# First expert rows fetched one block a group, weight remainders shared out anew, one copy moved ahead on ScalarE

## The chip, the cores and the metric

The kernel runs on one core of one Trainium2 chip. The metric is device time in microseconds (us), the median of several runs. The profile is of one execution; its times count from the start of the span, the first to the last instruction. PE is TensorE, DVE is VectorE, ACT is ScalarE, POOL is GpSimd, SP is SyncE.

## The reference, cut to what matters

Tokens (128 x 128) are turned into positions, and positions into rows of a table. Then come one attention layer with 16 heads of 16 and one mixture of eight experts (six of them picked per row) with a shared one, each on a normalised input and added to it.

```python
h = take(table, positions(x))                      # 128 x 128 rows of 256
n = layernorm(h)
q, k, v = split(n @ in_proj.T + in_bias)           # 16 heads of 16, over the first axis
h = h + (softmax(q k^T / 4) v) @ out_proj.T + out_bias
n = layernorm(h)
s = softmax(n @ router)                            # 8 experts, the best 6 by s
y = sum_e s_e * ((silu(n @ wg_e) * (n @ wu_e)) @ wd_e)  + shared expert
h = h + y
```

A column b of the batch has at most b + 2 different rows, since there are that many positions and the table has 129 of use. So the kernel works on 8384 compact rows in place of 16384, and copies them out at the end.

## The kernel before, in words

One Block has five streams, one for each engine, written out by hand; semaphores tie them together. There is no scheduler: the order on each engine is the order in the code, and a wait holds back everything behind it on its engine.

The work has two parts. The first, up to about 111 us, makes the attention's result in transposed form (`ctxT`) and prepares weights. The second is a loop over 22 chunks of 384 compact rows (`every_chunk(chunk)`) that does projection, normalisation, router and experts in products of two halves each (`split3`: high x high, high x remainder, remainder x high).

In the first part the 128 columns are worked off in 16 blocks of 8, called g. Blocks 0 to 6 are small ones. Blocks 7 to 15 (G1 is 7, NG is 16) go like this:

- `cv[:, g % 2]`, the values times the counts of the columns, is filled by ACT (five of eight columns, `cv_part`, L977) and by POOL (three of eight, L1526). The buffer has two halves, so the filling for block g waits until PE has done block g - 2 (semaphore unit_ps). Three instructions of POOL make one block.
- PE multiplies in four units q of 8 matmuls (L823). Ahead of block g it waits for both fillings (cv_act, cv_pool). Between the units it does the transposes (L690) of block g - 1.
- DVE divides each unit by its sums (L1316, after the reciprocal L1295), and ACT copies the transposes into `ctxT` (L1031, `columns_out`).
- Near the end of block 14 PE does `project(0, 0, t)` for t = 0, 1, 2 in between: behind units 14.2 and 14.3 and behind unit 15.0 (L703 to L705 on wo_hi, ctx_hi). These are the first products of the second part. They wait for ctx_high(0) of ACT (L1014) and ctx_low(0) of POOL (L1500).

Beside this the weights are split into a rounded half and a remainder. ACT writes the rounded halves (`weights_high`, L999 to L1008: wo, wdn in two pieces, then wgu in four, the last four behind `columns_out` of blocks 7 to 10). The remainders are DVE's (`weights_low(i)` for i = 0 to 10, L1244 to L1256, at the places in the table LOWS, keyed by block and unit) and, for four of the ten pieces of wgu, POOL's (L1532, semaphore split_pool). In DVE's stream i = 0 is wo and wr, 1 to 4 are wdn, 5 to 10 are wgu.

POOL also issues the gathers of embedding rows (`fetch_rows`, L1486 to L1488): one copy of indices and then three indirect DMAs, one for each 128 rows, into ctxT for the first chunk. Raw weights lie in parts of ctxT's memory, so these DMAs wait for split_dve and split_pool.

`last_key` (PE) makes a transposed vector in PSUM, and ACT copies it to ET129 (L1035, semaphore etk_sb). PE's sums over the heads (L675) wait for that copy.

The names in the order and trace rows: region is a shared buffer (cv, rden, ctxn and others), vals the values, small and special small ones, ctxT also holds raw weights.

Of the kernel before, what the change touches and what calls it, by code (L numbers as in the profile page):

```python
# [21 lines left out]
ACT = mybir.ActivationFunctionType  # L22
# [7 lines left out]
P = 128  # L30
# [135 lines left out]
def tower(nc, x, table, consts, rows_of, w_qk, w_v, b_qk, b_v, b_o, w_ffn, out):  # L166
    ctx = ExitStack()
    with ctx:
# [727 lines left out]
        def _(act):  # L896
# [65 lines left out]
            def small_columns_out(g):  # L962
                for n, (gg, b0, b1) in enumerate(SMALL):
                    if gg == g:
                        w = OFFSET[b1] - OFFSET[b0]
                        act.wait_ge(trs_ps, n + 1)
                        A(ctxT[:, :, OFFSET[b0]:OFFSET[b1]], bank[6 + n % 2].rearrange("p (k c) -> p k c", k=K)[:, :, 0:w],
                          ACT.Copy).then_inc(trs_out, 1)

            def cv_part(g, lo, hi):  # L970
                if g == G1 + 1:
                    act.wait_ge(us_ps, 4 * G1)
                if g == G1 + 2:
                    act.wait_ge(count_sb, 3)
                after(act, unit_ps, QUADS * (g - 1 - G1))
                for i in range(lo, hi):
                    last = A(cv[:, g % 2, i, :], v, ACT.Copy, scale=count[:, GB * g + i:GB * g + i + 1])  # L977
                if hi == 5:
                    last.then_inc(cv_act, 1)

            for g in range(G1):
                if g + 2 < G1:
                    cv_small_whole(g + 2)
                if g == 1:
                    act.wait_ge(q129_max, 1)
                    A(ETk, bank[0][0:H, D:D + P], ACT.Copy).then_inc(etk_sb, 1)
                    A(E129, bank[0][0:H, HW:HW + NPOS], ACT.Exp, bias=qmax).then_inc(q129_exp, 1)
                if g == G1 - 2:
                    act.wait_ge(count_sb, 1)
                    act.wait_ge(vb_sb, 1)  # L990
                    cv_part(G1, 0, 5)
                if g < G1 - 1:
                    small_columns_out(g)

            def weights_high(i):

                if i == 0:
                    act.wait_ge(ld_o, 16)
                    A(wo_hi[:, :], raw_o, ACT.Copy).then_inc(split_act, 1)  # L999
                    A(wr[:, :, 0, :], raw_r, ACT.Copy).then_inc(split_act, 1)  # L1000
                elif i < 3:
                    act.wait_ge(ld_dn, 16 * LOADS)
                    n = FB * D // 2
                    A(wdn_hi[:, n * (i - 1):n * i], raw_dn[:, n * (i - 1):n * i], ACT.Copy).then_inc(split_act, 1)
                else:
                    part_of, at = (i - 3) // 2, HALF // 2 * ((i - 3) % 2)
                    act.wait_ge(ld_gu[part_of], 16 * LOADS)
                    A(wgu_hi[:, part_of * HALF + at:part_of * HALF + at + HALF // 2], raw_gu[part_of][:, at:at + HALF // 2],  # L1008
                      ACT.Copy).then_inc(split_act, 1)
# [6 lines left out]
            def columns_out(g):  # L1016

                if g == G1:
                    act.wait_ge(count_ps, 2)
                if g == 8:  # L1020
                    act.wait_ge(split_dve, 2)
                if g == 9:
                    act.wait_ge(split_dve, 6)
                if g == 12:
                    act.wait_ge(split_dve, 12)
                    act.wait_ge(split_pool, 4)
                for n, (gg, b0, b1) in enumerate(BATCHES):
                    if gg == g:
                        for k in range(K):
                            act.wait_ge(tr_ps[k], n + 1)  # L1030
                            A(ctxT[:, k, OFFSET[b0]:OFFSET[b1]], bank[6 + k][:, 0:OFFSET[b1] - OFFSET[b0]], ACT.Copy).then_inc(tr_out, 1)  # L1031
                            yield

            act.wait_ge(etk_ps, 1)
            A(ET129[:, :], bank[1][:, P:P + H], ACT.Copy).then_inc(etk_sb, 1)  # L1035
            cv_part(G1 + 1, 0, 5)
            weights_high(0)
            weights_high(1)
            small_columns_out(G1 - 1)
            weights_high(2)  # L1040
            for g in range(G1, NG - 1):
                slot = 0
                for _ in columns_out(g):
# [68 lines left out]
        def _(dve):  # L1112
# [119 lines left out]
            def specials():  # L1232
                dve.wait_ge(q129_exp, 1)
                V.tensor_scalar(Ed, keep[0:H, C_ID:C_ID + H], E129[:, P:P + 1], None, ALU.mult)
                dve.wait_ge(vb_sb, 1)
                link(V.tensor_scalar(cVb, cVb, c129, None, ALU.mult))
                V.tensor_tensor(Vdiag, cVb, diag, ALU.mult).then_inc(special_sb, 1)
# [53 lines left out]
            def sums_inverse(g):  # L1291
                if g == NG - 1:
# [2 lines left out]
                V.reciprocal(rden[:, g % 2, :].rearrange("p (h b) -> p h b", b=GB),  # L1295
                             den[:, :, GB * g:GB * (g + 1)]).then_inc(rden_ready, 1)

            LOWS = {(7, 3): (0,), (8, 0): (1,), (8, 2): (2,), (8, 3): (3,), (9, 0): (4,), (9, 2): (5,), (9, 3): (6,),
                    (10, 2): (7,), (10, 3): (8,), (11, 2): (9,), (11, 3): (10,)}
            dve.wait_ge(ld_keep, 16)  # L1300
            specials()
            dve.wait_ge(den_ps, 1)
            dve.wait_ge(more_ps, 1)
            sums_inverse(G1)
            V.tensor_copy(den_more, bank[0][:, 0:H]).then_inc(more_sb, 1)
            for g in range(G1, NG):
                dve.wait_ge(rden_ready, g + 1 - G1)
                for q in range(QUADS):
                    u = QUADS * (g - G1) + q
                    dve.wait_ge(unit_ps, u + 1)  # L1310
                    if q == 0 and g == G1 + 1:
                        dve.wait_ge(trs_ps, len(SMALL))
                    if q == 0 and g >= G1 + 2:
                        for k in range(K):
                            dve.wait_ge(tr_ps[k], sum(gg <= g - 2 for gg, _, _ in BATCHES))
                    V.tensor_tensor(  # L1316
                        ctxn[:, g % 2, :, q * 4 * HD:(q + 1) * 4 * HD].rearrange("p b (h d) -> p h b d", h=4),
                        bank[4 + u % 2].rearrange("p (h b d) -> p h b d", h=4, b=GB),
                        rden[:, g % 2, q * 4 * GB:(q + 1) * 4 * GB].rearrange("p (h b) -> p h b", h=4).unsqueeze(3)
                        .to_broadcast([P, 4, GB, HD]), ALU.mult).then_inc(unit_norm, 1)  # L1320
                    if g < NG - 1 and q == (0 if g == NG - 2 else 1):
                        sums_inverse(g + 1)
                    for i in LOWS.get((g, q), ()):
                        weights_low(i)
                    if g == NG - 1 and q == 0:
                        residual(0, 0, 0)
                        residual(0, 0, 1)
                    if g == NG - 1 and q == 1:
                        residual(0, 0, 2)
                        variance(0)  # L1330
                    if g == NG - 1 and q == 2:
                        normalise(0, 0)

            dve.wait_ge(last_ps, 1)
# [129 lines left out]
        def _(pool):  # L1464
# [32 lines left out]
            def ctx_low(c):  # L1497
                after(pool, ctxhi_done, c + 1)
                n = rows_in(c)
                G.tensor_tensor(ctx_lo[:, :, 0:n], ctxT[:, :, bass.ds(c * C, n)], ctx_hi[:, :, 0:n].bitcast(F32), ALU.subtract).then_inc(ctxlo_done, 1)  # L1500
# [18 lines left out]
            for g in range(G1, NG):  # L1519
                if g == G1 + 1:  # L1520
                    pool.wait_ge(us_ps, 4 * G1)
                if g == G1 + 2:
                    pool.wait_ge(count_sb, 3)
                after(pool, unit_ps, QUADS * (g - 1 - G1))
                for i in range(5, GB):
                    last = G.tensor_scalar(cv[:, g % 2, i, :], v, count[:, GB * g + i:GB * g + i + 1], None, ALU.mult)  # L1526
                last.then_inc(cv_pool, 1)
                if 10 <= g < 14:
                    part_of, at = (g - 10) // 2, PIECE * (3 + g % 2)
                    to = part_of * HALF + at  # L1530
                    pool.wait_ge(split_act, 6 + 2 * part_of)
                    G.tensor_tensor(wgu_lo[:, to:to + PIECE], raw_gu[part_of][:, at:at + PIECE], wgu_hi[:, to:to + PIECE].bitcast(F32),  # L1532
                                    ALU.subtract).then_inc(split_pool, 1)
                if g == 12:
                    pool.wait_ge(ld_rows, 16)
                    pool.wait_ge(split_pool, 2)
                    pool.wait_ge(split_dve, 9)
                    for t in range(CT):
                        fetch_rows(0, 0)(t)
                if g == NG - 2:  # L1540
                    ctx_low(0)

            inverse_std(0)
            pool.wait_ge(last_ps, 1)
# [86 lines left out]
```

## Time and profile before

| what | us |
|---|---|
| time, median of 3 runs (lowest, highest) | 884.04 (882.98, 885.63) |
| the profiled execution's own time | 884.53 |
| its span | 882.3 |
| time outside the span | 2.2 |
| PE busy | 871.1 (99%) |
| first part, up to the first product of the experts | 111.0 |
| of it, PE idle from 76.89 | 5.3 |
| second part, 110.97 to 882.30 | 771.3, PE busy 768.6 |

A profile of this kernel is to be read from PE, which has almost no idle time. What can be saved outside of fewer matmuls is the little idle time that is left, and time at the lower granted clock. So the waits of PE are read first, then the timeline of the engine that released it. A matmul's duration in a row covers its way through the array, so that durations of neighbours overlap; the spacing of starts is what counts.

### The profile page before, as it was taken

The page shows a single profiled execution, that of the slowest core. Times are in us where ns is not written, and L with a number is a line of the kernel's source. Part 1 is how long each engine was busy: PE and PEld are TensorE (multiplying, and loading weights), DVE is VectorE, ACT ScalarE, POOL GpSimd, SP SyncE. Part 2 cuts the span into 40 slices and gives each one's busy share as a digit, 9 for nine tenths or more (in the row PEclk, how much of TensorE's full clock was granted, in tenths as well). Part 3 has the DMA queues.
Part 4 walks back from the last instruction along what each step waited for, and adds up shares of the span by engine and source line. Part 5 has one row for each costly group of instructions (what it writes and reads, how often), then busy time and mean ns, then how long its engine had stood idle before and what let it go on. Part 6 is the DMA issues. An engine that isn't in the chain of part 4 may idle for free.

```text
span 882.3 us, 17983 instructions
## 1 busy us (share of the span) xinstructions
PE 871.1 (99%) x6379; PEld 847.5 (96%) x6379; DVE 680.1 (77%) x1707; ACT 323.8 (37%) x723; POOL 534.6 (61%) x575
## 2 busy tenths in 40 slices
PE   9997999999999999999999999999999999999998
PEld 6897899999999999999999999999999999999998
DVE  6785577787887877878778778787787787787875
ACT  5765533333333233333333333323323323333232
POOL 4858254665666656656566566666665666666644
PEclk9998999999999999999999999999999999999999
DMA  3600010222222221221221212212212122122222
GB/s 123 181 1 19 7 30 19 49 87 72 55 86 54 67 90 36 85 79 49 84 72 56 84 41 81 83 44 84 72 55 85 42 84 79 49 84 66 57 70 78
DMA packets 25628, 58.30 MB, mean 66 GB/s; under 512 B 4866, under 2 KB 14596, under 8 KB 25540
## 3 DMA queue, kind: packets, MB, share of 16 engines
q0 software_dynamic: 9312, 25.44, 10.9%
q1 hardware_dynamic: 15364, 30.66, 9.7%
q10 hardware_dynamic: 864, 1.05, 0.4%
q8 instruction: 52, 0.85, 0.4%
q14 instruction: 36, 0.29, 0.1%
HBM read 31.96 MB, written 25.17 MB: 65 GB/s over the span
## 4 chain that ended last, share of the span: by engine, by line
PE 98%; issue 1%; ACT 1%; DVE 0%; POOL 0%; DVEq 0%; POOLq 0%
PE psum L704 28%; PE psum L703 28%; PE psum L705 28%; PE psum L823 4%; PE psum L735 2%; PE psum L690 1%; PE psum L745 1%; PE psum L497 1%; PE psum L747 1%; PE psum L651 1%; PE psum L635 1%; PE psum L675 0%; PE psum L516 0%; PE psum L596 0%; PE psum L806 0%
## 5 line engine op out<-in xcount | busy, mean ns | idle before, releaser
L1567 POOL TENSOR_TENSOR hid_lo<-region,hid_hi 128x384 fp32r<-128x384 f32 (+1 forms) x220 | 222.1, 1010 | 234.5 <-ACT hid_hi L1075 234.0
L703 PE MATMUL psum<-xT_hi,wgu_hi 128*128 128x384 f32 (+1 forms) x880 | 294.6, 335 | 0.0
L704 PE MATMUL psum<-xT_lo,wgu_hi 128*128 128x384 f32 (+1 forms) x880 | 294.1, 334 | 0.0
L705 PE MATMUL psum<-xT_hi,wgu_lo 128*128 128x384 f32 (+1 forms) x880 | 294.0, 334 | 0.0
L1075 ACT ACTIVATE hid_hi<-region 128x384 fp32r<-128x384 f32 (+1 forms) x220 | 115.0, 523 | 391.5 <-DVE region L1392 391.5
L703 PE MATMUL psum<-wdn_hi,hid_hi 128*128 128x256 f32 x660 | 190.7, 289 | 0.0
L705 PE MATMUL psum<-wdn_hi,hid_lo 128*128 128x256 f32 x660 | 185.8, 282 | 0.0
L704 PE MATMUL psum<-wdn_lo,hid_hi 128*128 128x256 f32 x660 | 185.6, 281 | 0.0
L703 PEld LDWEIGHTS psum<-xT_hi,wgu_hi 128*128 128x128 f32 x880 | 165.7, 188 | 0.3 <-ACT ctxT L1031 0.3
L704 PEld LDWEIGHTS psum<-xT_lo,wgu_hi 128*128 128x128 f32 x880 | 165.7, 188 | 0.0
L705 PEld LDWEIGHTS psum<-xT_hi,wgu_lo 128*128 128x128 f32 x880 | 165.2, 188 | 0.0
L1392 DVE TENSOR_TENSOR region<-psum,region 128x384 f32<-128x384 f32 (+1 forms) x220 | 121.3, 551 | 47.2 <-PE psum L705 43.4
L1070 ACT ACTIVATE region<-psum 128x384 f32<-128x384 f32 (+1 forms) x220 | 106.9, 486 | 117.6 <-PE psum L705 117.6
L1559 POOL DMA_INDIRECT region<-compact_rows,out_idx x125 | 122.5, 980 | 33.5 <-POOL out_idx L1555 16.5
L1404 DVE SCALAR_TENSOR_TENSOR region<-psum,small,region 128x256 f32<-128x256 f32 x264 | 125.6, 476 | 21.0 <-PE psum L705 18.8
L1406 DVE SCALAR_TENSOR_TENSOR region<-psum,small,region 128x256 f32<-128x256 f32 x264 | 127.8, 484 | 9.4
L703 PEld LDWEIGHTS psum<-wdn_hi,hid_hi 128*128 128x128 f32 x660 | 124.4, 188 | 1.9 <-issue 0.2
L704 PEld LDWEIGHTS psum<-wdn_lo,hid_hi 128*128 128x128 f32 x660 | 124.9, 189 | 0.0
L705 PEld LDWEIGHTS psum<-wdn_hi,hid_lo 128*128 128x128 f32 x660 | 124.7, 189 | 0.0
L1488 POOL DMA_INDIRECT region<-biased_rows,table_idx x66 | 66.1, 1002 | 24.5 <-POOL table_idx L1486 17.4
L1287 DVE TENSOR_TENSOR xT_lo<-psum,xT_hi 128x256 fp32r<-128x256 f32 x66 | 27.8, 424 | 54.5 <-ACT xT_hi L1058 54.4
L823 PE MATMUL psum<-region 128*128 128x128 f32 x288 | 41.4, 291 | 5.8 <-issue 5.3
(195 smaller groups left out, 1002.4 us busy)
## 6 DMA issues: line engine op xcount, KB each, us to landing
out<-region SPq DMA_DIRECT2D x20, 768.0 KB, 3.3
compact_rows<-region SPq DMA_DIRECT2D x21, 256.0 KB, 2.1
ctxT<-in_w_ffn SPq DMA_DIRECT2D x12, 320.0 KB, 3.9
compact_rows<-region SPq DMA_DIRECT2D x21, 128.0 KB, 1.7
region<-compact_rows,out_idx POOLq DMA_INDIRECT x125, 3.3
region<-biased_rows,table_idx POOLq DMA_INDIRECT x66
out<-region SPq DMA_DIRECT2D x1, 640.0 KB, 2.9
region<-in_w_qk ACTq DMA_DIRECT2D x1, 512.0 KB, 6.5
```

Of the source, the lines that this page charges most:

```text
L703: mm(o, lhs[0], rhs[0], start=start, stop=False)
L704: mm(o, lhs[0], rhs[1], start=False, stop=False)
L705: return mm(o, lhs[1], rhs[0], start=False, stop=stop)
L823: last = mm(o, ET[:, h, :], cv[:, g % 2, :, h * HD:(h + 1) * HD], start=whole or i == 0, stop=whole or i == 3, skip_group_check=not whole)
L1070: A(sg[:, j % 2, 0:rows_in(c)], bank[2 * (j % 2)][:, 0:rows_in(c)], ACT.Silu).then_inc(silu_done, 1)
L1075: A(hid_hi[:, (10 * par + j) % 4, 0:rows_in(c)], hid[:, j % 2, 0:rows_in(c)], ACT.Copy).then_inc(hhi_done, 1)
L1392: V.tensor_tensor(hid[:, j % 2, 0:n_rows], bank[2 * (j % 2) + 1][:, 0:n_rows], sg[:, j % 2, 0:n_rows], ALU.mult).then_inc(hid_done, 1)
L1404: V.scalar_tensor_tensor(a, b[:, 0:D], w[:, 2 * p:2 * p + 1], a, ALU.mult, ALU.add).then_inc(acc_half, 1)
L1406: V.scalar_tensor_tensor(a, b[:, D:2 * D], w[:, 2 * p + 1:2 * p + 2], a, ALU.mult, ALU.add).then_inc(acc_done, 1)
L1488: G.indirect_dma_start(out=(emb_first if first_chunk(c) else emb[:, par])[:, t, :], out_offset=None, in_=biased_dram[:, :], in_offset=bass ...
L1559: G.indirect_dma_start(out=gath[:, par, i, :], out_offset=None, in_=rows_dram[0:(m + 1) * C, :], in_offset=bass.IndirectOffsetOnAxis(ap=ou ...
L1567: G.tensor_tensor(hid_lo[:, slot, 0:n], hid[:, j % 2, 0:n], hid_hi[:, slot, 0:n].bitcast(F32), ALU.subtract).then_inc(hlo_done, 1)
```

## The change

Four things change, all in the first part. PE's and SP's streams stay as they are.

- ACT: the copy into ET129 goes from behind the two column copies of block 5 to ahead of them. Behind them `weights_high(0)`, `(1)` and `(2)` now stand around `cv_part(8)`, and `small_columns_out(6)` last.
- DVE: remainders 0, 1 and 2 go ahead of the sums' inverse of block 7. The other eight are spread over blocks 7 to 12 at fewer places a block. A wait for split_pool 4 is new ahead of normalise(0, 0).
- POOL: the four pieces of wgu go from blocks 10 to 13 to blocks 10, 11, 14 and 15. The three gathers of chunk 0, together in block 12 before, come one each behind the products of blocks 12, 13 and 14. `ctx_low(0)` goes from behind block 14's work to behind block 15's.
- The waits in `columns_out` follow: fewer pieces are awaited at 12, the rest at 14 and 15.

```diff
@@ ACT
                     cv_part(G1, 0, 5)
+                    act.wait_ge(etk_ps, 1)
+                    A(ET129[:, :], bank[1][:, P:P + H], ACT.Copy).then_inc(etk_sb, 1)
...
                 if g == 12:
                     act.wait_ge(split_dve, 12)
+                    act.wait_ge(split_pool, 2)
+                if g == 14:
+                    act.wait_ge(split_pool, 3)
+                if g == 15:
                     act.wait_ge(split_pool, 4)
...
-            act.wait_ge(etk_ps, 1)
-            A(ET129[:, :], bank[1][:, P:P + H], ACT.Copy).then_inc(etk_sb, 1)
-            cv_part(G1 + 1, 0, 5)
             weights_high(0)
             weights_high(1)
+            cv_part(G1 + 1, 0, 5)
+            weights_high(2)
             small_columns_out(G1 - 1)
-            weights_high(2)
@@ DVE
-            LOWS = {(7, 3): (0,), (8, 0): (1,), (8, 2): (2,), (8, 3): (3,), (9, 0): (4,), (9, 2): (5,), (9, 3): (6,),
-                    (10, 2): (7,), (10, 3): (8,), (11, 2): (9,), (11, 3): (10,)}
+            LOWS = {(7, 3): (3,), (8, 1): (4,), (9, 0): (5,), (9, 2): (6,), (10, 1): (7,), (11, 0): (8,), (11, 2): (9,), (12, 1): (10,)}
             dve.wait_ge(ld_keep, 16)
             specials()
+            for i in range(3):
+                weights_low(i)
...
                     if g == NG - 1 and q == 2:
+                        dve.wait_ge(split_pool, 4)
                         normalise(0, 0)
@@ POOL
-                if 10 <= g < 14:
-                    part_of, at = (g - 10) // 2, PIECE * (3 + g % 2)
+                if g in (10, 11, 14, 15):
+                    part_of, at = g // 12, PIECE * (3 + g % 2)
...
                     pool.wait_ge(split_dve, 9)
-                    for t in range(CT):
-                        fetch_rows(0, 0)(t)
-                if g == NG - 2:
-                    ctx_low(0)
+                if 12 <= g < 12 + CT:
+                    fetch_rows(0, 0)(g - 12)
+            ctx_low(0)
```

On POOL, from the values of block 12 to the end of the blocks; before (`TENSOR_SCALAR ... x3` is one block's filling, wgu_lo a remainder, table_idx the indices, DMA a gather):

```order
L1526 TENSOR_SCALAR region<-vals 128x256 x3
L1532 TENSOR_TENSOR wgu_lo<-ctxT,wgu_hi 128x512
L1486 COPY table_idx<-rows_sb 128x3
L1488 DMA ctxT<-biased_rows,table_idx 128x256 x3
L1526 TENSOR_SCALAR region<-vals 128x256 x3
L1532 TENSOR_TENSOR wgu_lo<-ctxT,wgu_hi 128x512
L1526 TENSOR_SCALAR region<-vals 128x256 x3
L1500 TENSOR_TENSOR ctx_lo<-ctxT,ctx_hi 128x768
L1526 TENSOR_SCALAR region<-vals 128x256 x3
```

and now:

```order
L1532 TENSOR_SCALAR region<-vals 128x256 x3
L1492 COPY table_idx<-rows_sb 128x3
L1494 DMA ctxT<-biased_rows,table_idx 128x256
L1532 TENSOR_SCALAR region<-vals 128x256 x3
L1494 DMA ctxT<-biased_rows,table_idx 128x256
L1532 TENSOR_SCALAR region<-vals 128x256 x3
L1538 TENSOR_TENSOR wgu_lo<-ctxT,wgu_hi 128x512
L1494 DMA ctxT<-biased_rows,table_idx 128x256
L1532 TENSOR_SCALAR region<-vals 128x256 x3
L1538 TENSOR_TENSOR wgu_lo<-ctxT,wgu_hi 128x512
L1506 TENSOR_TENSOR ctx_lo<-ctxT,ctx_hi 128x768
```

Between the fillings of blocks 12 and 13 stood a remainder, the index copy and three gathers, and now the index copy and one gather; ctx_lo stood ahead of block 15's filling and is now two instructions behind it.

On ACT, from the filling of block 7 to the transposes of block 6; before (`vals 128x256 x5` is a filling, `ctxT<-psum` a column copy, ET the copy into ET129):

```order
L977 ACTIVATE region<-vals 128x256 x5
L967 ACTIVATE ctxT<-psum 128x2x220
L967 ACTIVATE ctxT<-psum 128x2x144
L1035 ACTIVATE ET<-psum 128x16
L977 ACTIVATE region<-vals 128x256 x5
L999 ACTIVATE wo_hi<-ctxT 128x512
L1000 ACTIVATE wr<-ctxT 128x2x8
L1004 ACTIVATE wdn_hi<-ctxT 128x1280
L967 ACTIVATE ctxT<-psum 128x2x206
```

and now:

```order
L977 ACTIVATE region<-vals 128x256 x5
L993 ACTIVATE ET<-psum 128x16
L967 ACTIVATE ctxT<-psum 128x2x220
L967 ACTIVATE ctxT<-psum 128x2x144
L1001 ACTIVATE wo_hi<-ctxT 128x512
L1002 ACTIVATE wr<-ctxT 128x2x8
L1006 ACTIVATE wdn_hi<-ctxT 128x1280
L977 ACTIVATE region<-vals 128x256 x5
L1006 ACTIVATE wdn_hi<-ctxT 128x1280
L967 ACTIVATE ctxT<-psum 128x2x206
```

ET stands directly behind block 7's filling, and the filling of block 8 has gone behind three weight copies.

## Rows read from the trace of the kernel before

**Rows 1.** The page: busy time of each engine, share of the span, instructions.

```profile
PE 871.1 (99%) x6379; PEld 847.5 (96%) x6379; DVE 680.1 (77%) x1707; ACT 323.8 (37%) x723; POOL 534.6 (61%) x575
```

**Rows 2.** Waits of PE over the span: who waited for whom, us, times, longest.

```profile
PE psum L823 <- issue: 5.3, 1, 5.3
...
PE psum L675 <- ACT ET L1035: 0.8, 1, 0.8
```

**Rows 3.** Stretches, one PE block each, then the loop: length, busy (x) by engine, PEclk, DMA share, GB/s.

```profile
55.66:61.04 5.38, 5.16 (x50) 4.84 (x49) 5.38 (x9) 4.62 (x11) 3.81 (x3) 1.00 0.00 0
61.04:66.64 5.60, 5.30 (x49) 4.99 (x49) 5.60 (x8) 4.52 (x11) 4.70 (x5) 1.00 0.00 0
66.64:71.71 5.07, 5.07 (x51) 4.99 (x49) 4.99 (x8) 4.63 (x11) 4.61 (x4) 1.00 0.01 3
71.71:76.89 5.18, 5.18 (x51) 4.99 (x48) 4.38 (x8) 4.64 (x10) 3.12 (x3) 1.00 0.00 0
76.89:82.20 5.31, 0.00 (x0) 0.03 (x1) 0.47 (x1) 1.14 (x2) 4.73 (x6) 0.94 0.23 74
82.20:90.30 8.10, 8.10 (x49) 8.10 (x49) 3.10 (x5) 3.50 (x8) 5.73 (x6) 0.62 0.01 2
...
110.97:882.30 771.33, 768.60 (x5227) 758.68 (x5226) 605.39 (x1552) 254.57 (x551) 469.59 (x493) 1.00 0.21 66
```

**Rows 4.** Timeline of POOL, 55 to 93 us: start, length, instruction, idle before.

```profile
55.86 3.81 POOL L1526 TENSOR_SCALAR region<-vals 128x256 f32<-128x256 f32 x3 [2.09 <-PE psum L823]
61.94 1.27 POOL L1532 TENSOR_TENSOR wgu_lo<-ctxT,wgu_hi 128x512 fp32r<-128x512 f32 x1 [2.27 <-ACT wgu_hi L1008]
63.19 3.16 POOL L1526 TENSOR_SCALAR region<-vals 128x256 f32<-128x256 f32 x3
...
72.79 1.78 POOL L1532 TENSOR_TENSOR wgu_lo<-ctxT,wgu_hi 128x512 fp32r<-128x512 f32 x1 [1.54 <-ACT wgu_hi L1008]
74.52 0.18 POOL L1486 COPY table_idx<-rows_sb 128x3 uint32<-128x3 uint32 x1
75.62 1.20 POOL L1488 DMA_INDIRECT ctxT<-biased_rows,table_idx  x1 [0.92 <-POOL table_idx L1486]
...
78.39 0.95 POOL L1488 DMA_INDIRECT ctxT<-biased_rows,table_idx  x1 [0.31 <-issue]
79.38 2.73 POOL L1526 TENSOR_SCALAR region<-vals 128x256 f32<-128x256 f32 x3
82.08 1.25 POOL L1532 TENSOR_TENSOR wgu_lo<-ctxT,wgu_hi 128x512 fp32r<-128x512 f32 x1
...
86.01 1.81 POOL L1500 TENSOR_TENSOR ctx_lo<-ctxT,ctx_hi 128x768 fp32r<-128x768 f32 x1
90.20 2.72 POOL L1526 TENSOR_SCALAR region<-vals 128x256 f32<-128x256 f32 x3 [2.37 <-PE psum L823]
```

**Rows 5.** Timeline of PE around the start of block 14 and the first projection.

```profile
90.30 1.07 PE L823 MATMUL psum<-region 128*128 128x128 f32 x8
...
93.70 0.36 PE L703 MATMUL psum<-wo_hi,ctx_hi 128*128 128x256 f32 x1
```

**Rows 6.** TensorE's granted clock by microsecond: length, busy PE, PEclk, DMA share, GB/s.

```profile
81.00:82.00 1.00, 0.00 (x0) 0.79 0.00 0
...
88.00:89.00 1.00, 1.00 (x10) 0.80 0.00 0
```

**Rows 7.** Timeline of ACT: the copy for the sums and the second piece of wgu_hi.

```profile
41.18 0.19 ACT L1035 ACTIVATE ET<-psum 128x16 f32<-128x16 f32 x1
...
60.60 1.26 ACT L1008 ACTIVATE wgu_hi<-ctxT 128x1280 fp32r<-128x1280 f32 x1
```

**Rows 8.** Timeline of DVE: the sums' inverse, a remainder of wdn, one beside POOL's.

```profile
45.70 0.96 DVE L1295 RECIPROCAL region<-psum 128x128 f32<-128x128 f32 x1 [3.66 <-PE psum L678]
...
52.17 0.82 DVE L1250 TENSOR_TENSOR wdn_lo<-ctxT,wdn_hi 128x640 fp32r<-128x640 f32 x1
...
62.01 1.75 DVE L1256 TENSOR_TENSOR wgu_lo<-ctxT,wgu_hi 128x512 fp32r<-128x512 f32 x1
```

## The prediction

> **What bounds the kernel now.** I read the page first [rows 1]: PE is busy for 871.1 of 882.3 us and nothing else is near it. So time can only come from PE's idle spots, from the granted clock, or from fewer matmuls, and the change leaves PE's stream as it was. The waits of PE come next [rows 2]. Over the whole span there are two that this change can touch: 5.3 us once, with no releaser named, and 0.8 us behind ACT's copy into ET129. The stretches by block [rows 3] show where the 5.3 us lie: between blocks 12 and 13, from 76.89 to 82.20, with PE at zero and POOL busy for 4.73 of 5.31 us. The loop behind 110.97 has PE busy for 768.60 of 771.33 us and the change does not enter it, so I count it as it stands, at 771.3.
>
> The timeline of POOL [rows 4] names the releaser. Block 13 needs POOL's filling of cv. POOL had done its remainder at 74.57, then copied indices and issued three gathers, one after the other, until 79.34, and only then filled cv, from 79.38 for 2.73 us, to 82.11. PE started at 82.20, 0.09 us later. So the gathers stood between two fillings, and before them the remainder at 72.79 had itself waited 1.54 us for ACT's last wgu_hi.
>
> The stop has a second price. Block 13 took 8.10 us at a mean granted clock of 0.62, where blocks 11 and 12 of nearly the same work took 5.07 and 5.18 us at 1.00 [rows 3]. The clock fell in the microsecond from 81 and came back in that from 88 [rows 6], so it went down to the lower level, 1.2 GHz, only more than 4.1 us after PE's last matmul. Taking 5.15 us as block 13's length at the full clock, the low clock cost 2.95 us. The two together are 5.31 + 2.95 = 8.26 us.
>
> **The copy into ET129.** Before it starts at 41.18 [rows 7], behind two column copies, and PE waits 0.77 us for it. Now it follows block 7's filling and is ready about 0.8 us earlier, when PE ends its transposes. So the wait goes, at most 0.8 us and at least nothing if the sums then wait for another engine. I take 0.77. The column copies move back by one short instruction (0.19 us), and nobody waits for them for several us.
>
> ACT's filling of block 8 goes behind weight copies of together some 2 us. It is wanted only when block 8 begins on PE near 50 us, and even 2 us later it ends by 45.5. That costs nothing.
>
> **Remainders 0 to 2 ahead of the sums' inverse.** DVE sat idle for 3.66 us before that inverse at 45.70 [rows 8]. The three cost 0.7 + 0.2 + 2 x 0.82 = 2.5 us, from the same kind of rows. They have to wait for ACT's copies, the last of which now ends near 43.2, so they end near 44.9, and the inverse would start at 45.70 - 0.77 = 44.93. It fits by nothing to spare. If it is 0.5 us late, PE's third unit of block 7 has about that much room. From nothing to 0.5 us, I take nothing.
>
> **Blocks 8 to 12 on DVE.** DVE was full in blocks 9 and 10 (5.38 of 5.38 and 5.60 of 5.60 us), which took 0.31 and 0.53 us more than block 11's 5.07 [rows 3]. With at most two remainders a block, part of that 0.84 us goes. But at (8, 1), (10, 1) and (12, 1) a remainder now stands with the reciprocal in one gap, and PE may wait for the next unit's division: up to 0.82 us of remainder each. From 0.84 won to 1 us lost. It matters little, since POOL is next to be late, as follows; I take nothing.
>
> **POOL, one row of work without a gap.** Its chain begins when ACT's second wgu_hi ends, before at 61.86 [rows 7], now some 0.5 us earlier: 61.4. From there, with spacings of [rows 4]:
>
> - block 10's remainder 1.25, block 11's filling 3.13, block 11's remainder 1.25, block 12's filling 3.13: 8.76;
> - indices and the first gather, 74.52 to 76.82: 2.30;
> - block 13's filling 2.70, which ends at 61.4 + 13.8 = 75.2;
> - the second gather 1.26 (0.31 and 0.95), block 14's filling 2.70, remainder 1.25, third gather 1.26;
> - block 15's filling 2.70, remainder 1.25, and ctx_low 1.81.
>
> Together 26.0 us, which is 87.4. The unhindered durations are low where DVE works on its own remainders at the same time: a remainder on POOL took 1.78 us in place of 1.25 at 72.79, a filling 3.16 in place of 2.73, and an issue 1.20 in place of 0.95. Two remainders, one filling and two issues at those values add 2.0 us; the DVE remainders are few by then, so I add 0.5: 87.9. The earliest is 87.0 (chain start 0.9 us earlier), the latest 89.6.
>
> The trace shows this pair: 1.78 us when a remainder of DVE ran at 72.7, 1.25 us at 82.08 when DVE only divided out of PSUM [rows 4], and DVE's own took 1.75 us beside POOL's [rows 8]. The Trainium skill (GPSIMD Engine Reference, "Key points") says the same of its cause, that POOL shares its SBUF interfaces with VectorE and contends with VectorE instructions that have two SBUF inputs. By that rule the pieces moved to blocks 14 and 15 are cheap, since no DVE remainder is left there; without it they would be costed like the one at 72.79 and the sum would be 1.1 us more, inside the bounds above.
>
> **Where the wait goes.** Block 13's filling ends at 75.2 to 75.9 and PE, 0.77 us ahead of before, ends block 12 at about 76.1. So PE goes straight on, and ends block 13 at 81.25. The new late item is ctx_low(0). PE wants it for the first projection, 3.40 us into block 14 (90.30 to 93.70 [rows 5]), so at 84.65. Before, it was done at 87.8, long ahead of 93.70. Now it stands behind block 15's filling and remainder, and block 15's filling cannot start before PE leaves block 13 (before it started at 90.20, 0.10 us ahead of block 14). Even with no backlog on POOL that is 2.70 + 1.25 + 1.81 = 5.8 us after block 14's start against 3.4. So a wait of at least 2.4 us is built in. By the chain ctx_low ends at 87.9, PE starts the projection at 88.0 and waits about 3.3 us there. Queued behind it on PE are the rest of block 14, block 15 and the loop; everything shifts by what this start shifts.
>
> The sum: 93.70 - 88.0 = 5.7 us. The other way round: 5.31 + 2.95 + 0.77 won, 3.3 given back, 5.7. What follows the projection is unchanged and PE-bound: the new waits for split_pool 3 and 4 and DVE's for 4 are met by about 86, before block 15 begins, and the third gather is issued near 82 and read by DVE some 10 us later. Against the profiled execution's own 884.53 this is 878.8. That execution lies 0.5 us above the median of 884.04.
>
> **Rival 1: the clock falls in the new wait.** The clock is at 1.2 GHz for some time and costs again 2.95 us, as in block 13: 878.8 + 2.95 = 881.8. Against it: before, PE stood for over 4.1 us at the full clock [rows 6], and the new wait is 3.3 us. For it: that is a single observation, and with contention the wait is up to 5 us. The Trainium skill (TensorE: Matmul & The Clock Gate, "The HAM clock gate") has an idle stretch take the full clock away and says that the moment varies from run to run. 14%.
>
> **Rival 2: POOL is slower throughout, and the kernel with it.** If sharing memory access with DVE holds every filling of blocks 11 to 15 at 3.81 us, as at 55.86 [rows 4], and every remainder at 1.78, the chain is 5 x 3.81 + 4 x 1.78 + 4.8 for the gathers + 1.8 = 32.8 us, ctx_low ends at 94.2, and after some 9 us of idle time the clock surely falls: 94.3 + 2.95 against 93.70, so 3.5 us slower, 888.1. It decides from the point where the chain is 2.9 us longer than mine and the clock falls too. Against it: the fillings at 79.38 and 90.20 took 2.73 and 2.72 us, with DVE dividing. 3%.
>
> **Rival 3: the 5.3 us are not POOL's.** No releaser is named, and something else might hold block 13. Then only the copy's 0.8 us comes, and the new wait of ctx_low costs up to 3: about 884 to 886. Against it stands the 0.09 us between the filling's end and PE's start. 3%.
>
> **How the numbers follow.** My case has 80%, and its own range is 93.70 less 87.1 and 89.7, so 6.6 and 4.0 us saved: 877.9 to 880.5. The range for 8 in 10 also reaches to rival 1 and is opened by half a microsecond below for an earlier DVE: 877.4 to 882.0. A change of 0.3% (2.7 us) is about what a measurement of this kernel can tell from none; faster by that means below 881.4. All of my case lies there. Rival 1 lies just above, so within 0.3%. Rival 2 is slower by more, rival 3 within or slower. That gives 0.80 faster, 0.16 the same, 0.04 slower.
>
> **What would show it.** In the profile of the changed kernel: no wait of PE ahead of the sums or at most 0.1 us; no idle time between blocks 12 and 13 beyond 0.8 us; block 13 near 5.15 us at clock 1.00; POOL without a gap over 1 us from 61 to 88; a wait of PE of 2.4 to 4 us ahead of the first projection, in block 14, with ctx_low as releaser, ending near 88; the loop 771.3 us. I am wrong if the clock drops at that wait, if block 13 still waits over 2 us for POOL, or if the loop's length changes.

## The result, and the profile after

The changed kernel takes 878.80 us (median of 4, 877.49 to 879.13) against 883.86 before (median of 4, 882.98 to 885.63): a ratio of 0.9937, 95% interval 0.9925 to 0.9949. It is faster by 5.1 us, and the forecast was 878.8. The profiled execution took 878.59, its span is 876.8 us. That the number fits to the tenth is partly luck; two of its terms missed, in opposite directions, as shown below.

The waits of PE over the span, changed kernel (who waited for whom, us in total, times, longest), which answer to [rows 2]:

```profile
PE psum L703 <- POOL ctx_lo L1506: 2.5, 1, 2.5
...
PE psum L823 <- POOL region L1532: 0.5, 1, 0.5
```

The 5.3 us ahead of block 13 and the 0.8 us behind ACT's copy are both gone. In their place stand 2.5 us ahead of the first projection, with ctx_low as releaser, and 0.5 us ahead of block 11.

The stretches of the changed kernel (length, busy time and count of PE, PEld, DVE, ACT and POOL, granted clock, DMA share, GB/s): blocks 11 and 12, block 13, block 14 up to its third unit, the wait, what follows, the loop. The last row starts 0.07 us ahead of the first expert product (105.38). They answer to [rows 3].

```profile
64.93:69.90 4.97, 4.97 (x48) 4.97 (x49) 4.05 (x7) 4.14 (x11) 4.34 (x5) 1.00 0.00 0
69.90:75.20 5.30, 5.18 (x52) 5.02 (x49) 4.33 (x8) 4.76 (x11) 4.80 (x5) 1.00 0.08 25
75.20:80.34 5.14, 5.14 (x48) 5.14 (x49) 3.40 (x6) 4.44 (x10) 4.94 (x6) 1.00 0.10 29
80.34:83.99 3.65, 3.65 (x34) 3.46 (x32) 2.81 (x5) 3.42 (x7) 3.61 (x5) 1.00 0.16 36
83.99:86.48 2.49, 0.00 (x2) 0.03 (x1) 0.69 (x1) 1.00 (x3) 2.34 (x2) 1.00 0.00 0
86.48:91.26 4.78, 4.78 (x28) 4.78 (x29) 0.69 (x1) 0.94 (x2) 0.00 (x0) 0.64 0.00 0
...
105.31:876.80 771.49, 768.69 (x5228) 758.68 (x5226) 605.91 (x1552) 254.73 (x552) 470.62 (x493) 1.00 0.21 66
```

Block 13 now takes 5.14 us at the full clock, where it took 8.10. The wait of 2.49 us follows, with POOL busy for 2.34 of it, and then a stretch at a mean clock of 0.64. The loop is as long as before.

The timeline of POOL in the changed kernel (start, length, instruction, idle before), which answers to [rows 4]:

```profile
60.49 1.28 POOL L1538 TENSOR_TENSOR wgu_lo<-ctxT,wgu_hi 128x512 fp32r<-128x512 f32 x1 [3.50 <-ACT wgu_hi L1010]
61.74 3.09 POOL L1532 TENSOR_SCALAR region<-vals 128x256 f32<-128x256 f32 x3
64.80 1.27 POOL L1538 TENSOR_TENSOR wgu_lo<-ctxT,wgu_hi 128x512 fp32r<-128x512 f32 x1
66.05 3.08 POOL L1532 TENSOR_SCALAR region<-vals 128x256 f32<-128x256 f32 x3
69.09 0.18 POOL L1492 COPY table_idx<-rows_sb 128x3 uint32<-128x3 uint32 x1
70.18 1.21 POOL L1494 DMA_INDIRECT ctxT<-biased_rows,table_idx  x1 [0.92 <-POOL table_idx L1492]
71.44 2.73 POOL L1532 TENSOR_SCALAR region<-vals 128x256 f32<-128x256 f32 x3
...
80.60 2.73 POOL L1532 TENSOR_SCALAR region<-vals 128x256 f32<-128x256 f32 x3
83.31 1.26 POOL L1538 TENSOR_TENSOR wgu_lo<-ctxT,wgu_hi 128x512 fp32r<-128x512 f32 x1
84.54 1.79 POOL L1506 TENSOR_TENSOR ctx_lo<-ctxT,ctx_hi 128x768 fp32r<-128x768 f32 x1
```

This is the unbroken row of work that the prediction drew: from 60.49 to 86.33 us, 25.8 us. The fillings of blocks 12 and 13 end at 69.1 and 74.2, each ahead of its need. Only block 11's filling, ending at 64.83, is late: PE starts block 11 at 64.93.

The granted clock by microsecond, PE alone (length, busy and count, clock, DMA share, GB/s), changed kernel, which answers to [rows 6]:

```profile
85.00:86.00 1.00, 0.00 (x0) 1.00 0.00 0
86.00:87.00 1.00, 0.52 (x4) 0.91 0.00 0
87.00:88.00 1.00, 1.00 (x7) 0.50 0.00 0
...
89.00:90.00 1.00, 1.00 (x7) 0.50 0.00 0
90.00:91.00 1.00, 1.00 (x10) 0.88 0.00 0
```

The clock fell to the lower level (0.50, 1.2 GHz) just after PE had gone on at 86.48, and came back in the microsecond from 90.

Where the 5.5 us between the two spans (882.3 and 876.8) come from can be read off four starts of PE: the sums, the first projection, the first expert product, and the end.

| stretch | before | after | difference |
|---|---|---|---|
| start of the span to the sums' first matmul | 41.52 | 39.91 | -1.61 |
| sums to the first projection | 52.18 | 46.57 | -5.61 |
| first projection to the first expert product | 17.27 | 18.90 | +1.63 |
| to the end | 771.33 | 771.42 | +0.09 |

Of the first 1.61 us only half is the change's. The 22 matmuls on zeros with which PE begins took 7.68 us in the one profiled execution and 6.91 in the other, in code that the change does not touch, and the first query and key products began 0.78 us apart. The copy into ET129 makes the remaining 0.83.

### The profile page after: what moved, and what is told of

Read it like the earlier page. It is cut to its first block, busy times and chain, and to the rows that moved or that the text cites. A ratio compares the mean times of both kernels' runs of the same rounds, so it can differ in the third digit from the quotient of the medians.

```text
span 876.8 us, 17986 instructions
## 1 busy us (share of the span) xinstructions
PE 868.8 (99%) x6379; PEld 846.0 (96%) x6379; DVE 679.5 (78%) x1707; ACT 323.7 (37%) x723; POOL 533.4 (61%) x575
## 4 chain that ended last, share of the span: by engine, by line
PE 90%; POOL 2%; ACT 0%; issue 0%; POOLq 0%
PE psum L703 28%; PE psum L704 28%; PE psum L705 28%; PE psum L735 2%; POOL region L1532 1%; PE psum L745 1%; PE psum L747 1%; PE psum L823 1%; PE psum L690 1%; POOL ctxT L1494 0%; PE psum L806 0%; POOL wgu_lo L1538 0%; POOL ctx_lo L1506 0%; PE psum L827 0%; ACT xT_hi L1062 0%
```

## The experiments

The theory: POOL's queue sets the time from block 11 to the first projection; the change takes gathers out from between two fillings, and puts ctx_low at the end of the queue, where it makes a new, smaller wait with a low clock behind it. The rivals: the gain is the copy's and DVE's, the gathers were not what held block 13, the clock has no price of its own, or the parts add. All of these were timed beside the kernel before, whose median was 883.97, 883.96 and 883.93 us in the three sets. DVE's new places were only taken out of the changed kernel, and the new order of ACT's weight copies was not tried by itself.

### ctx_low back ahead of block 15's filling

```diff
-            ctx_low(0)
+                if g == NG - 2:
+                    ctx_low(0)
```

> The changed kernel with ctx_low(0) taken back to where it stood before, ahead of block 15's filling on POOL. Theory (the wait only moved): POOL is free at 80.6 us, ctx_low then ends near 82.4, ahead of the 83.8 at which TensorE wants it, and block 15's filling and remainder still end by 86.5, when block 15 begins. So the 2.5 us wait ahead of the first projection goes and with it the low clock behind it (about 1.7 us): 4.2 us less than the changed kernel, about 874.5 us. Rival (the filling is the tight one): pushing block 15's filling back by 1.8 us makes block 15 wait instead, and the time stays at 877 to 879 us.

Measured: 874.88 us (874.29 to 875.14), ratio 0.9891, 0.9877 to 0.9905. The timelines of POOL and of PE in this kernel:

```profile
80.39 1.02 POOL L1494 DMA_INDIRECT ctxT<-biased_rows,table_idx  x1 [0.16 <-issue]
81.44 1.83 POOL L1506 TENSOR_TENSOR ctx_lo<-ctxT,ctx_hi 128x768 fp32r<-128x768 f32 x1
83.22 2.73 POOL L1532 TENSOR_SCALAR region<-vals 128x256 f32<-128x256 f32 x3
85.93 1.26 POOL L1538 TENSOR_TENSOR wgu_lo<-ctxT,wgu_hi 128x512 fp32r<-128x512 f32 x1
```

```profile
83.79 1.07 PE L823 MATMUL psum<-region 128*128 128x128 f32 x8
84.62 0.36 PE L703 MATMUL psum<-wo_hi,ctx_hi 128*128 128x256 f32 x1
...
87.83 1.07 PE L823 MATMUL psum<-region 128*128 128x128 f32 x8
```

ctx_low ends at 83.27, ahead of the projection at 84.62, which starts without a wait. Block 15's filling ends at 85.95 and is wanted only at 87.83. So both needs are met, and the theory's 4.2 us less came as 3.9. The stretch from the first projection to the first expert product is 17.34 us at clock 1.00, as before the change. This version beats both kernels. The other rival is out: no wait took the place of this one.

### The wait filled with matmuls on zeros

```diff
                 after(pe, ctxhi_done, c + 1)
+                if first_chunk(c) and t == 0:
+                    fill(22, bank[1][:, 0:D])
```

> The changed kernel with 22 matmuls on zeros (256 columns each, into a bank that the projection then overwrites) put in the wait ahead of the first projection; they compute nothing that is used. Theory (the wait has a second price in the clock): the wait for ctx_low stays and ends at the same time, but the clock stays at 1.00, and the 1.7 us lost behind it come back: about 877.1 us, and all executions alike. Rival (the low clock costs nothing because something else limits that stretch): 878.8 us, unchanged. If the extra matmuls take longer than the wait, at most 0.3 us are lost.

Measured: 878.68 us (877.27 to 879.23), ratio 0.9933, 0.9920 to 0.9945. By the median that is the rival's number. By the profile it is not. PE alone, the added matmuls, the stretch behind them, and a stretch early on:

```profile
85.54:88.07 2.53, 2.53 (x24) 1.00 0.00 0
88.07:105.43 17.36, 16.97 (x129) 1.00 0.05 17
```

```profile
17.00:18.00 1.00, 1.00 (x19) 0.67 0.00 0
18.00:19.00 1.00, 1.00 (x7) 0.50 0.07 16
```

With matmuls in the wait the stretch behind it took 17.36 us at the full clock, not 18.90. So the low clock there had cost 1.5 us. But this execution had a low stretch at 17 to 21 us instead, and 24 matmuls there (the transposes at L596) took 4.51 us, where they take 3.02. The two of six executions with a mean clock of 1.000 took 877.27 and 877.52, much as the changed kernel's one at 1.000 (877.49); the four at 0.998 took 878.62 to 879.23. The step inside the theory holds, the total forecast did not.

### The wait filled with matmuls on data

```diff
+                if first_chunk(c) and t == 0:
+                    for n in range(19):
+                        mm(bank[1][:, 0:D], ctx_hi[:, n % K, 0:P], wo_hi[:, 0:D], start=True, stop=True)
```

> The changed kernel with 19 matmuls of 256 columns on real data in the wait ahead of the first projection, into the bank that the projection overwrites; they compute nothing that is used. Beside the run with zeros this tells whether the operands matter for the clock. Theory (any matmul in the wait keeps the clock): as with zeros, the stretch from the first projection to the first expert product takes 17.3 us in place of 18.9, and executions without another low stretch come at 877.3. Rival (zeros did not keep the clock in four of six executions, data will): all executions near 877.2 us.

Measured: 878.85 us (877.32 to 879.02), ratio 0.9933, 0.9921 to 0.9946. As with zeros: 88.32 to 105.67 is 17.35 us, and the profiled execution has a low stretch at 10 to 14 us. Two of five executions had a mean clock of 1.000, at 877.32 and 877.83. So data or zeros makes no difference that shows. Why the early low stretch came in both of these profiles and in no other one is open. In both the 22 first matmuls ended early (the next ones started at 7.06 and 7.03 us) and PE then waited 1.33 and 1.46 us for a weight load; but with fewer zeros, below, PE waited 2.1 us there and the profile has no low stretch.

### The copy alone, on the kernel before

```diff
                     cv_part(G1, 0, 5)
+                    act.wait_ge(etk_ps, 1)
+                    A(ET129[:, :], bank[1][:, P:P + H], ACT.Copy).then_inc(etk_sb, 1)
...
-            act.wait_ge(etk_ps, 1)
-            A(ET129[:, :], bank[1][:, P:P + H], ACT.Copy).then_inc(etk_sb, 1)
             cv_part(G1 + 1, 0, 5)
```

> The kernel before with the copy into ET129 alone moved ahead of the two column copies. Theory: the 0.77 us wait ahead of the sums goes and nothing takes its place, but POOL's chain hangs on ACT's wgu_hi copies, which also come 0.8 us earlier, so all of it moves: 883.86 - 0.8 = 883.1 us. Rival (the sums then wait for something else, or block 13 waits as long as before from the clock's end): 883.9 us, no change.

Measured: 882.53 us (881.55 to 885.01), ratio 0.9981, 0.9972 to 0.9990. The 0.77 us wait is gone, the wait ahead of block 13 is 5.33 us as before, and everything between came earlier: 1.4 us by the medians, 0.8 expected. Some of the medians' difference is how often the clock was low. Among executions with a mean clock of 0.996 the means are 882.7 (7) and 883.7 (11), so 1.0 us. The profiled execution is the lowest, 881.55, and its clock behind the same wait is worth a look, PE alone:

```profile
80.74 2.04 PE L823 MATMUL psum<-region 128*128 128x128 f32 x8 [5.33 <-issue]
```

```profile
80.00:81.00 1.00, 0.26 (x1) 0.66 0.00 0
...
83.00:84.00 1.00, 1.00 (x8) 0.64 0.00 0
```

The clock was low for about 3.4 us here and not for 6.8 (worked out from the shares of these rows and those between at 0.50). So the wait of 5.3 us does not by itself set how long the clock stays low.

### The gathers alone, on the kernel before

```diff
-                    for t in range(CT):
-                        fetch_rows(0, 0)(t)
+                if 12 <= g < 12 + CT:
+                    fetch_rows(0, 0)(g - 12)
```

> The kernel before with the three gathers of chunk 0 spread over blocks 12, 13 and 14, and nothing else changed (remainders stay in blocks 10 to 13, ctx_low ahead of block 15's filling). Theory (POOL's queue): two gathers less ahead of block 13's filling, 2 x 1.26 = 2.5 us, so block 13 waits about 2.8 us in place of 5.3; ctx_low ends near 87.9, just ahead of the first projection. 883.86 - 2.5 = 881.3 us if the clock still falls as long, down to 878.4 if it does not. Rival (the gathers were not what held block 13): 883.9 us.

Measured: 880.45 us (880.09 to 882.24), ratio 0.9963, 0.9950 to 0.9976. The wait ahead of block 13 and the two starts around it, PE:

```profile
79.08 2.04 PE L823 MATMUL psum<-region 128*128 128x128 f32 x8 [2.82 <-issue]
80.92 0.87 PE L690 MATMUL psum<-keep,region 98*128 98x98 f32 x4
81.58 1.52 PE L823 MATMUL psum<-region 128*128 128x128 f32 x8
82.94 0.52 PE L690 MATMUL psum<-keep,region 98*128 98x98 f32 x4
```

2.82 us, as the two gathers' 2 x 1.26 would have it. That gives 2.5 us, and the rest of the 3.5 is the clock. It came back after 3.4 us in this profile, and four of six executions have a mean clock of 0.998, where all 17 of the kernel before have 0.996 or 0.994. So the gathers held block 13 for 2.5 of its 5.3 us.

### The gathers back together, in the changed kernel

```diff
-                if 12 <= g < 12 + CT:
-                    fetch_rows(0, 0)(g - 12)
+                    for t in range(CT):
+                        fetch_rows(0, 0)(t)
```

> The changed kernel with the three gathers back together in block 12. Theory (one queue on POOL, so gains do not add): block 13's filling ends 2.5 us later, near 76.7, and block 13 waits some 1.6 us; but the first projection is set by the end of ctx_low, which then ends only about 1.1 us later than in the changed kernel. So 878.8 + 1.1 = 879.9 us, less than a third of the 3.5 us that spreading them won on the kernel before. Rival (the effects add): 878.8 + 3.5 = 882.3 us.

Measured: 880.08 us (878.42 to 883.82), ratio 0.9956, 0.9940 to 0.9971. That is 1.3 us above the changed kernel. The waits of PE:

```profile
PE psum L823 <- POOL region L1532: 2.5, 2, 2.1
PE psum L703 <- POOL ctx_lo L1506: 2.1, 1, 2.1
```

Block 13 waits 2.1 us, where 1.6 was expected, and the projection 2.1. The executions scatter with the clock: three at a mean of 1.000 took 878.4 to 879.5, one at 0.994 took 883.8. The interval overlaps that of the changed kernel, so the size of the loss is not well known, but the rival's 882.3 lies outside. The parts do not add.

### ctx_low early and the gathers together

The edits of the first run and of the one above, together.

> ctx_low(0) early, and the three gathers back together in block 12. Theory (with ctx_low out of the queue's end, the gathers count in full): block 13 waits 2.1 us as in the run with the gathers together, nothing later waits, and the clock falls in most executions for 1.7 us: 874.9 + 2.1 = 877.0 where it does not, 878.7 where it does, against only 1.3 us that the gathers made in the changed kernel. Rival (spreading the gathers is worth the same 1 us everywhere): 876 us.

Measured: 878.42 us (876.73 to 878.55), ratio 0.9934, 0.9918 to 0.9951. Beside it on the same chip the kernel with ctx_low early took 874.71. So the gathers are worth 3.7 us here, of which 2.0 stand between executions at a mean clock of 1.000 (one here, four there). Block 13 waits 2.1 us; the one execution with a mean clock of 1.000 took 876.73, the four at 0.998 took 878.21 to 878.55. The profiled execution is that one: a wait of 2.1 us without a low clock behind it. The eight matmuls behind the wait take 1.13 us; with the low clock of the run before they took 2.04. The row is PE's:

```profile
77.67 1.13 PE L823 MATMUL psum<-region 128*128 128x128 f32 x8 [2.08 <-POOL region L1532]
```

The rival is out.

### DVE's remainders back at their old places

In the changed kernel, the table LOWS of before, and no remainders ahead of the sums' inverse.

> The changed kernel with VectorE's eleven remainders back at the places of the kernel before. Theory (POOL's queue sets the stretch, and VectorE only stretches POOL's instructions where both read two tensors of the shared memory): POOL's remainder of block 11 takes 1.78 in place of 1.27 us and little else changes, so ctx_low ends about 0.5 us later: 879.3 us. Rival (the new places are where the gain is, since VectorE was full in blocks 9 and 10): 1.2 us or more are lost, 880.0 us or above.

Measured: 881.07 us (878.10 to 883.16), ratio 0.9967, 0.9957 to 0.9978. That is 2.3 us above the changed kernel and over four times what was expected; the rival's number. The mechanism is the theory's all the same. The timelines of POOL and DVE in this kernel:

```profile
64.70 1.78 POOL L1537 TENSOR_TENSOR wgu_lo<-ctxT,wgu_hi 128x512 fp32r<-128x512 f32 x1
...
69.58 0.72 POOL L1491 COPY table_idx<-rows_sb 128x3 uint32<-128x3 uint32 x1
71.22 1.67 POOL L1493 DMA_INDIRECT ctxT<-biased_rows,table_idx  x1 [0.92 <-POOL table_idx L1491]
...
86.00 1.79 POOL L1505 TENSOR_TENSOR ctx_lo<-ctxT,ctx_hi 128x768 fp32r<-128x768 f32 x1
```

```profile
69.58 0.68 DVE L1260 TENSOR_TENSOR wgu_lo<-ctxT,wgu_hi 128x512 fp32r<-128x512 f32 x1
...
71.12 0.69 DVE L1260 TENSOR_TENSOR wgu_lo<-ctxT,wgu_hi 128x512 fp32r<-128x512 f32 x1 [0.26 <-ACT wgu_hi L1010]
```

The sums start at the same time in both (39.90 and 39.91), and ctx_low ends 1.46 us later. Of that, POOL's remainder at 64.70 makes 0.51, the index copy 0.54 (0.72 for 0.18) and the gather's issue 0.46 (1.67 for 1.21). The last two ran just when DVE did a remainder. The wait at the projection rose from 2.5 to 3.4 us. The rest is the clock: five of ten executions have a mean of 0.996 or 0.994, which none of the changed kernel's four has. Between executions at 0.998 the difference is 1.5 us (means 880.4 of four and 878.9 of three), which is what ctx_low came later.

### POOL's last two remainders back in blocks 12 and 13

```diff
-                if g in (10, 11, 14, 15):
-                    part_of, at = g // 12, PIECE * (3 + g % 2)
+                if 10 <= g < 14:
+                    part_of, at = (g - 10) // 2, PIECE * (3 + g % 2)
```

> The changed kernel with POOL's last two remainders back in blocks 12 and 13 (the gathers stay spread, ctx_low stays last). Theory: the one in block 12 waits for ScalarE's last rounded copy, which ends near 70.9, so block 13's filling ends near 77.3 and block 13 waits about 2.3 us; the chain to ctx_low is as long as before but starts from that wait, and ends some 1.9 us later: 880.7 us. Rival (moving them only shifts work within POOL's queue): 878.8 us.

Measured: 879.62 us (879.18 to 881.01), ratio 0.9953, 0.9940 to 0.9966, so 0.8 us above the changed kernel, not 1.9; the interval is wide enough to hold both the theory's 880.7 and the rival's 878.8, so the profile has to tell them apart. The chain did come as expected (remainder at 71.41 behind 1.87 us for ACT, block 13 waiting 2.3 us, ctx_low ending at 88.82). But the clock now fell at the end of that wait and was low in block 13. The rows are POOL's and PE's:

```profile
84.32 2.72 POOL L1532 TENSOR_SCALAR region<-vals 128x256 f32<-128x256 f32 x3 [0.23 <-PE psum L823]
```

```profile
PE psum L823 <- POOL region L1532: 2.8, 2, 2.3
...
PE psum L703 <- POOL ctx_lo L1506: 0.9, 1, 0.9
```

PE's slow block 13 held POOL back by 0.23 us only, and PE then waited 0.9 us for ctx_low in place of 2.5. So here the low clock fell where PE would have waited anyway and was nearly free; in the changed kernel it fell behind the last wait and cost 1.6 us. That is not so in every queue: with the gathers together POOL stood idle for 2.84 us until PE left block 13, which at the low clock took 6.78 us (77.64 to 84.42) and not 5.14, and ctx_low came later for it. I had left the clock out of this forecast.

### Fewer matmuls on zeros at the start

In the kernel with ctx_low early, 16 in place of 22.

> The kernel with ctx_low(0) early, and 16 in place of 22 of the matmuls on zeros with which TensorE starts (they compute nothing that is used). In the profiles so far the length of those 22 varies from 6.3 to 7.7 us with the moment at which the clock comes up, and the first real products then wait for a weight load that lands at 9.0 to 9.3 us. Theory (the load sets the start, the zeros only keep the clock): at best the start moves from 9.9 to 9.3 us, and the longer wait brings a low clock early on in most executions, 1.5 us: 874.3 where it does not, 876 where it does, median not under 874.9. Rival (the zeros are the bound): 1.4 to 2 us gained, 873 us.

Measured: 874.91 us (874.49 to 876.32), ratio 0.9901, 0.9883 to 0.9919. The wait at the start, PE:

```profile
PE psum L516 <- DMA region<-in_w_qk: 2.1, 1, 2.1
```

Nothing is gained: the products begin at 9.32 us, with the load's landing. Three executions at 1.000 took 874.49 to 874.91, two at 0.998 took 876.25 and 876.32. The zeros are not the bound. The low clock came in two of five executions, not in most as expected, and where it fell in them no profile shows.

### ctx_low early once more

> The kernel with ctx_low(0) early once more, beside the two above on the same chip, and to see how often its clock falls at all. Theory (no idle time, no low clock): 874.3 to 875.2 us in nearly all executions, with a mean clock of 1.000. Rival (the four executions seen so far were luck, and a low stretch early in the program comes here as often as in the runs with the wait filled, 7 of 11): a median near 876.3 us.

Measured: 874.71 us (874.60 to 874.87), ratio 0.9892, 0.9873 to 0.9912. In all eight executions of this kernel, over the two sets, the mean clock was 1.000, and they lie within 0.9 us. The rival is out.

## Why the prediction was right, point by point

**What held block 13: right.** POOL's queue did, and the gathers are about half of it. Spreading them alone took 2.5 us off the wait and left 2.8. The other part is the remainder of block 12 with its wait for ACT: with the gathers spread and that remainder back in the changed kernel, block 13 waits 2.3 us again, and with the gathers together and the remainder gone it waits 2.1. Only both moves together free it.

**The copy: right.** 0.77 was forecast; the profile shows 0.83, and alone it gives 1.0 us at equal clock.

**Remainders ahead of the sums: right.** DVE ended the last at 43.90 and waited another 0.20 us for the sums.

**Blocks 8 to 12: one small miss, and a right answer with the wrong reason.** I took nothing for DVE's new places, on the ground that POOL would be next. POOL was, 0.5 us late ahead of block 11, but from the sums to the end of block 12 PE took 35.17 us after 35.37, so nothing was lost in total. The places do matter all the same: with the old ones the kernel loses 2.3 us. They act on POOL, by stretching its instructions, more than on PE. My allowance of 0.5 us for such stretching was for the changed kernel and turned out not to be needed there.

**POOL's chain: right.** 26.0 us were summed and 25.8 measured. Its start was set at 61.4 and came at 60.49, of which 0.78 is the luckier start of that execution. One reading behind the allowance was wrong: an issue of 1.20 us in place of 0.95 was put to a remainder of DVE beside it, but the first gather takes 1.20 or 1.21 us in both kernels, and in neither does a remainder of DVE run then (in the changed kernel one ends at 70.10, and the issue is at 70.18).

**Where the wait goes: right in place, too long.** The projection waits for ctx_low, 2.49 us, where I had 3.3 and 2.4 as the least. The mis-sized term is the 0.5 us of contention; the row of work was 0.15 us shorter than summed, and it began another 0.13 us earlier. That leaves the wait near the 2.4 us that were built in by the order of the queue.

**The clock: wrong.** The step that failed is "before, PE stood for over 4.1 us at the full clock [rows 6], and the new wait is 3.3 us". I gave it 14% that the clock falls. It fell at that wait in the profile, which the prediction had named as a sign of being wrong; by the mean clock of 0.998 three of four executions had a low stretch, though only the profile shows where. The mechanism is rival 1's, with its size off: 1.6 us measured, against the 2.95 that I had from the kernel before, where the low stretch was twice as long (6.8 us against 3.4). The copy-alone run has 3.4 us behind the same wait of 5.3, so the 2.95 was one of two sizes.

**The sum.** From the sums' first matmul to the first projection 4.9 us were forecast (5.7 less the copy's 0.77) and 5.6 measured, so 0.7 too little; the copy came within 0.1; the clock took back 1.6 that were not forecast; and the start of the profiled execution gave 0.8 that is no part of the change. 4.9 + 0.8 was the forecast, 5.6 + 0.8 - 1.6 - 0.1 (the loop) + 0.8 is what the profiles show, 5.5. Between the medians it is 5.1.

## What to carry to other kernels

When work is taken out from between two urgent instructions of an in-order engine, follow that engine's queue to its end and ask what now comes last; here one instruction that was 5.9 us early became 2.5 us late, and moving it two places forward was worth as much again as most of the change (3.9 us). An engine's wait has to be costed together with the clock behind it, and a wait's length alone did not tell whether the clock would fall. Two edits to one queue are not to be added: the same edit was worth 3.5 us, 1.3 and 3.7 in three settings.

## What the runs showed of the hardware

- The granted clock did not fall at a fixed time after PE stopped. By the shares in the rows it fell some 4.7 us after the stop in the kernel before, still within the wait, and after 2.49 us of idle time in the changed kernel it fell 0.3 us after PE had gone on, 2.8 us after the stop. After 2.1 us of idle time in block 13 it fell in the kernel with the gathers together, and in one profiled execution of the kernel with ctx_low early and the gathers together it did not. The prediction's comparison with "over 4.1 us at the full clock" was therefore no guard. The Trainium skill (TensorE: Matmul & The Clock Gate, "What's actually happening") has the clock judged apart from the kernel's own start, which varies the moment of a change from run to run; the traces agree, with the same 22 matmuls taking 6.3 to 7.7 us in different profiled executions: from 5 to 6 us PE did 3 of them in the kernel before and 6 in the changed one. The rows of the granted clock read 1.00 there, so this rests on the spacing alone.
- A low stretch of 3.4 us cost 1.5 to 1.7 us, and executions come in steps of it: in the kernel with ctx_low early and the gathers together 876.7 and 878.4, in the one with fewer zeros 874.7 and 876.3.
- A remainder on DVE stretches also POOL's smallest work beside it: an index copy of 128x3 from 0.18 to 0.72 us, the issue of an indirect DMA from 1.21 to 1.67 us. The Trainium skill (GPSIMD Engine Reference, "Key points") has POOL share its SBUF interfaces with VectorE and contend with VectorE instructions that have two SBUF inputs. The traces agree: a remainder has two, and beside DVE's divisions out of PSUM, which have one, POOL's remainders took 1.27 us, not 1.78. By that rule and these rows, DVE's remainders belong where POOL is idle.
